# Another order of projection tiles and attention steps in the front of an attention and expert kernel, with smaller changes to its stores, waits and buffers

### Which function is being tuned?

```python
h = layernorm(x)
q, f, v = silu(h @ Wq), h @ Wf, h @ Wi              # 16 heads of 128
g = log_sigmoid(f);  k = 1 - exp(g)
H_t = H_{t-1} * exp(g_t)[:, None] + outer(k_t, v_t)   # per head, 128 x 128
o_t = (q_t / sqrt(128)) @ H_t
x1 = x + (rms_norm(o) * g_weight) @ Wo
y = layernorm(x1)
e = argmax(softmax(y @ gate_w.T));  p = its probability   # 2 experts
out = x1 + p * ((silu(y @ w_gate[e].T) * (y @ w_up[e].T)) @ w_down[e].T)
```

### What was edited?

The order of a head's tiles in heads 1 to 12 becomes Q Q Q Q F V F V F V F V, where it was Q Q Q Q F F F F V V V V. One step A, one B and one C, of three successive groups, now stand together behind four tiles of a head: the second Q and the first three V. The outputs of the last head stay in SBUF for all four slices. In the routing stage there are four tiles of x, where there were three, the rank step is after the fourth column block, and the waits for the last stores of normalized rows move behind the barrier, to GpSimd. The zero block is written later, and the second group of row tiles waits for its loads step by step.

```diff
-                quanta += [("Q", h, s) for s in range(NSL)] + [("F", h, s) for s in range(NSL)]
-                quanta += [("V", (h - 1) // 4 + 1, 4 * ((h - 1) % 4) + s) for s in range(NSL)]
+                quanta += [("Q", h, s) for s in range(NSL)]
+                for s in range(NSL):
+                    quanta += [("F", h, s), ("V", (h - 1) // 4 + 1, 4 * ((h - 1) % 4) + s)]
...
-        late = [slot0[12] + i for i in (0, 2, 4, 8, 10)]
-        late += [slot0[h] + i for h in (13, 14, 15) for i in (0, 1, 4, 5)]
-        late += [len(quanta) + i for i in range(6)]
+        turn_at = [slot0[h] + i for h in range(1, 12) for i in (1, 5, 7, 9)]
+        turn_at += [slot0[12] + i for i in (0, 2, 5, 7, 9, 11)]
+        turn_at += [slot0[h] + i for h in (13, 14, 15) for i in (0, 1, 4, 5)]
+        turn_at += [len(quanta) + i for i in range(6)]
         at_slot = {}
         for g in range(4 * NH):
-            if g < 44:
-                b0 = slot0[g // 4 + 1] + 3 * (g % 4)
-                at = (b0, b0 + 2, b0 + 4)
-            else:
-                at = late[g - 44:g - 41]
+            at = turn_at[g:g + 3]
...
-            at_home = (4 * (NH - 1), 4 * (NH - 1) + 1)
+            at_home = tuple(range(4 * (NH - 1), 4 * NH))
...
-                for r in range(PD // 128):
-                    sy.dma_start(out=x1_d[4 * T + 512 * r:4 * T + 512 * (r + 1), :].rearrange(
-                        "(p c) d -> p (c d)", c=4), in_=czero).then_inc(s_c2, 16)
...
                     sy.wait_ge(s_oe, g + 1)
+                    if g == 4:
+                        for r in range(PD // 128):
+                            sy.dma_start(out=x1_d[4 * T + 512 * r:4 * T + 512 * (r + 1), :].rearrange(
+                                "(p c) d -> p (c d)", c=4), in_=czero).then_inc(s_c2, 16)
...
-                        if g >= 3:
+                        if g >= 3 and g not in at_home:
                             s_.wait_ge(s_ost[g % 3], 16 * len([k for k in range(g % 3, g, 3) if k not in at_home]))
                         s_.wait_ge(s_pC, g + 1)
-                        to = osl01[g % 4][:, (NH - 1) * 512:NH * 512] if g in at_home else osb[g % 3][:]
+                        to = osb[g % 3][:]
+                        if g in at_home:
+                            to = osl01[g % 4][:, (NH - 1) * 512:NH * 512] if g % 4 < 2 else olast[g % 4 - 2][:]
...
-            xt = [Ep(nc.sbuf_tensor(f"xt{i}", [128, H], F32)) for i in range(3)]
+            xt = [Ep(nc.sbuf_tensor(f"xt{i}", [128, H], F32)) for i in range(4)]
...
-                    if i + 3 < CH:
+                    if i + 4 < CH:
                         sy.wait_ge(s_nd, i + 1)
-                        sy.wait_ge(s_x1[i % 3], 16 * (i // 3 + 1))
-                        load_x(i + 3)
-                for j in range(2):
-                    sy.wait_ge(s_xlst[j], 16 * (CH // 2))
+                        sy.wait_ge(s_x1[i % 4], 16 * (i // 4 + 1))
+                        load_x(i + 4)
...
-                        if db == 2 and i >= 1:
+                        if db == 3 and i >= 1:
                             rank(i - 1)
...
                 g.wait_ge(s_idx, 1)
+                for i in range(2):
+                    g.wait_ge(s_xlst[i], 16 * (CH // 2))
...
-                    sy.dma_start(out=xs[:, j * H:(j + 1) * H], in_=xsT_d[j]).then_inc(s_xld, 16)
+                    sy.dma_start(out=xs[:, j * H:(j + 1) * H], in_=xsT_d[j]).then_inc(s_xld[(0, 0, 0, 1, 1, 1, 2, 2, 3)[j]], 16)
...
-                    if gi == 1:
-                        t.wait_ge(s_xld, 16 * n_t[1])
                     for ch in range(NCH):
                         for loc, (f, tl, off, w, first, last) in enumerate(gsteps[gi]):
+                            if gi == 1 and ch + f == 0:
+                                t.wait_ge(s_xld[loc], 16 * w)
```

More of the change, by code:

```diff
@@ L192, in build_program @@
         osl01 = [xb[:, 8192 * i:8192 * (i + 1)] for i in (2, 3)]
+        olast = [wo_scope.enter_context(nc.sbuf_tensor(f"olast{i}", [128, 512], BF16)) for i in range(2)]
         with ExitStack() as ph:
@@ L589, in front_vector @@
                 sc.then_inc(s_gw, 1)
-        s_xt = [sem("s_xt0"), sem("s_xt1"), sem("s_xt2")]
+        s_xt = [sem(f"s_xt{i}") for i in range(4)]
         s_prep = sem("s_prep")
@@ L607, in build_program @@
         s_tab = sem("s_tab")
-        s_x1 = [sem("s_x1a"), sem("s_x1b"), sem("s_x1c")]
+        s_x1 = [sem(f"s_x1{i}") for i in "abcd"]
         s_xlst = [sem("s_xlst0"), sem("s_xlst1")]
@@ L660, in load_o @@
                 def load_o(s):
-                    sy.dma_start(out=osl2[s][:], in_=o_s[s]).then_inc(s_osl[s], 16)
+                    sy.dma_start(out=osl2[s][:, 0:(NH - 1) * 512],
+                                 in_=o_s[s][:, 0:(NH - 1) * 512]).then_inc(s_osl[s], 16)
                 def load_x(i):
-                    sy.dma_start(out=xt[i % 3][:], in_=x_tm[i * 128:(i + 1) * 128, :]
-                                 ).then_inc(s_xt[i % 3], 16)
+                    sy.dma_start(out=xt[i % 4][:], in_=x_tm[i * 128:(i + 1) * 128, :]
+                                 ).then_inc(s_xt[i % 4], 16)
                 sy.dma_start(out=gdt[:], in_=grep[0]).then_inc(s_gd, 16)
@@ L669, in route_sync @@
                 load_x(1)
-                sy.dma_start(out=xt[2][:], in_=grep[1]).then_inc(s_gd, 16)
+                load_x(2)
+                sy.dma_start(out=xt[3][:], in_=grep[1]).then_inc(s_gd, 16)
                 for s in range(2, NSL):
@@ L676, in route_sync @@
                         sy.wait_ge(s_nb, 1)
-                        load_x(2)
+                        load_x(3)
                     sy.wait_ge(s_xl, i + 1)
@@ L681, in route_sync @@
                     sy.dma_start(out=x1_d[512 * i:512 * (i + 1), :].rearrange("(p c) d -> p (c d)", c=4),
-                                 in_=xt[i % 3][:]).then_inc(s_x1[i % 3], 16)
-                    if i + 3 < CH:
+                                 in_=xt[i % 4][:]).then_inc(s_x1[i % 4], 16)
+                    if i + 4 < CH:
                         sy.wait_ge(s_nd, i + 1)
-                        sy.wait_ge(s_x1[i % 3], 16 * (i // 3 + 1))
-                        load_x(i + 3)
-                for j in range(2):
-                    sy.wait_ge(s_xlst[j], 16 * (CH // 2))
+                        sy.wait_ge(s_x1[i % 4], 16 * (i // 4 + 1))
+                        load_x(i + 4)
             def route_scalar(s_):
@@ L696, in prep @@
                         s_.wait_ge(s_ssq, s)
-                    s_.activation(osq[:], osl2[s][:, :], AF.Square).then_inc(s_prep, 1)
+                    sq = s_.activation(osq[:, 0:(NH - 1) * 512], osl2[s][:, 0:(NH - 1) * 512], AF.Square)
+                    tail = osl2[s][:, (NH - 1) * 512:NH * 512] if s < 2 else olast[s - 2][:]
+                    sq = s_.activation(osq[:, (NH - 1) * 512:NH * 512], tail, AF.Square)
+                    sq.then_inc(s_prep, 1)
                 prep(0)
@@ L712, in route_scalar @@
                         s_.wait_ge(s_xlst[i % 2], 16 * (i // 2))
-                    s_.activation(xlt[i % 2][:], xt[i % 3][:], AF.Identity, scale=rlt[:, i:i + 1],
+                    s_.activation(xlt[i % 2][:], xt[i % 4][:], AF.Identity, scale=rlt[:, i:i + 1],
                                   bias=nbt[:, i:i + 1]).then_inc(s_xl, 1)
@@ L737, in route_vector @@
                 v.wait_ge(s_gd, 48)
-                v.tensor_tensor(gdt[:], gdt[:], xt[2][:], ALU.subtract)
+                v.tensor_tensor(gdt[:], gdt[:], xt[3][:], ALU.subtract)
                 v.memset(cntb[:, 0:1], 0.0)
@@ L743, in route_vector @@
                 for i in range(CH):
-                    x1 = xt[i % 3]
+                    x1 = xt[i % 4]
                     c = slice(i, i + 1)
                     v.wait_ge(s_r3, i // 4 + 1)
-                    v.wait_ge(s_xt[i % 3], 16 * (i // 3 + 1))
+                    v.wait_ge(s_xt[i % 4], 16 * (i // 4 + 1))
                     for db in range(4):
@@ L836, in route_tensor @@
                         for k in range(NK):
-                            mm = t.matmul(pw[gd % 6][:], osl2[s][:, k * 512 + tc:k * 512 + tc + 128],
+                            ok = osl2[s][:, k * 512 + tc:k * 512 + tc + 128]
+                            if s >= 2 and k == NH - 1:
+                                ok = olast[s - 2][:, tc:tc + 128]
+                            mm = t.matmul(pw[gd % 6][:], ok,
                                           wod[db][:, k * 512:(k + 1) * 512],
@@ L867, in build_program @@
         s_xst = [sem("s_xst0f"), sem("s_xst1f")]
-        s_xld = sem("s_xld")
+        s_xld = [sem(f"s_xld{i}") for i in range(4)]
         s_ws = [sem(f"s_ws{i}") for i in range(NSLOT)]
@@ L1057, in experts_pool @@
                     table_rows(u)
-                for i in range(3):
-                    g.wait_ge(s_x1[i], 16 * len(range(i, CH, 3)))
+                for i in range(4):
+                    g.wait_ge(s_x1[i], 16 * (CH // 4))
                 gather_weights(1)
```

### What did one profiled run look like?

How to read it: one execution, slowest core, us unless ns; L and a number is a source line. 1 busy time by engine, 2 the same in 40 slices (tenths; PEclk the granted TensorE clock), 3 DMA queues, 4 the chain that set the end, 5 groups by cost and what they waited for, 6 DMA issues and landing times.

```text
span 4156.8 us, 60203 instructions; the slowest of 8 cores (4130.3 to 4156.8 us)
## 1 busy us (share of the span) xinstructions
PE 3894.5 (94%) x22735; PEld 2067.0 (50%) x22944; DVE 1443.2 (35%) x2952; ACT 1076.3 (26%) x1444; POOL 481.3 (12%) x541
## 2 busy tenths in 40 slices
PE   6999999868959999999999999799999999999998
PEld 2444444433424444444444444456565756566564
DVE  6655555556641212212112122122323232332323
ACT  3544544542211000000000000222232322232232
POOL 1000000000013111111111111211111111111112
PEclk9999999979979999999999999899999999999999
DMA  8313133236669999899999889998777777777776
GB/s 140 44 31 53 31 52 52 54 80 188 160 166 195 190 173 178 157 167 164 157 166 156 152 153 177 189 212 147 138 133 134 140 132 134 139 131 136 139 131 167
DMA packets 93880, 564.88 MB, mean 136 GB/s; under 512 B 12144, under 2 KB 20336, under 8 KB 35328
## 3 DMA queue, kind: packets, MB, share of 16 engines
q0 software_dynamic: 73520, 489.95, 66.7%
q1 hardware_dynamic: 20080, 71.08, 6.3%
HBM read 950.45 MB, written 57.46 MB: 242 GB/s over the span
## 4 chain that ended last, share of the span: by engine, by line
PE 80%; DMA 7%; DVE 5%; DVEq 2%; issue 2%; ACT 2%; another core or an unknown queue 0%; POOL 0%; SPq 0%; ACTq 0%; POOLq 0%
PE pg L1258 23%; PE pu L1264 23%; PE py L1286 22%; PE pp L350 7%; DMA x_d<-xt 4%; PE pp L342 3%; DVE fA L546 1%; DVEq L580 1%; DMA o_s<-osb 1%; DVE fw L552 1%; DVE hbb L581 1%; DMA ctabs<-ctab 1%; DVE fu L541 1%; DMA xb<-x_fm 1%; DVEq L542 1%
## 5 line engine op out<-in xcount | busy, mean ns | idle before, releaser
L1258 PE MATMUL pg<-xs,wslt 128*128 128x512 bf16 (+1 forms) x4096 | 827.2, 355 | 24.4 <-DMA xs<-xsT_d 12.3
L1264 PE MATMUL pu<-xs,wslt 128*128 128x512 bf16 (+1 forms) x4096 | 818.0, 353 | 0.0
L1286 PE MATMUL py<-wslt,hb 128*128 128x512 bf16 x3504 | 773.4, 379 | 5.1 <-DVE yac L1210 0.9
L1196 DVE TENSOR_TENSOR hb<-tmp,pu 128x512 bf16<-128x512 bf16 (+3 forms) x384 | 204.3, 532 | 1640.6 <-PE pu L1264 1580.1
L1010 POOL DMA_INDIRECT wslt<-wall,idxw x384 | 360.0, 937 | 2432.8 <-PE pu L1264 1466.8
L1139 ACT ACTIVATE tmp<-pg 128x512 bf16<-128x512 f32 (+3 forms) x384 | 181.1, 472 | 1716.9 <-PE pg L1258 1630.5
L1258 PEld LDWEIGHTS pg<-xs,wslt 128*128 128x128 bf16 x4096 | 400.4, 98 | 400.8 <-issue 37.8
L1264 PEld LDWEIGHTS pu<-xs,wslt 128*128 128x128 bf16 x4096 | 401.3, 98 | 375.6 <-issue 2.4
L1210 DVE SCALAR_TENSOR_TENSOR yac<-py,tabu,yac 128x512 f32<-128x512 f32 x544 | 408.6, 751 | 498.4 <-PE py L1286 496.5
L1286 PEld LDWEIGHTS py<-wslt,hb 128*128 128x128 bf16 x3584 | 349.9, 98 | 420.0 <-issue 1.4
L1122 ACT COPY wp<-wslt 128x2048 bf16 x192 | 355.1, 1896 | 409.5 <-PE py L1286 347.1
(11 more groups left out here) (142 smaller groups left out, 2432.8 us busy)
## 6 DMA issues: line engine op xcount, KB each, us to landing
xt<-x_tm SPq DMA_DIRECT2D x16, 1024.0 KB, 7.8
x_d<-xt SPq DMA_DIRECT2D x16, 1024.0 KB, 14.6
xb<-x_fm POOLq DMA_DIRECT2D x16, 512.0 KB, 43.4
wod<-wi POOLq DMA_DIRECT2D x4, 2048.0 KB, 19.8
wqb<-wq POOLq DMA_DIRECT2D x16, 512.0 KB, 6.0
wfb<-wf POOLq DMA_DIRECT2D x16, 512.0 KB, 9.8
xln_d<-xlt SPq DMA_DIRECT2D x16, 512.0 KB, 8.7
o_s<-osb SPq DMA_DIRECT2D x62, 128.0 KB, 2.0
```

Of the source, the lines that this page charges most:

```text
L1196: v.tensor_tensor(hb[:, c0:c0 + w * 128], tmp4[n % 2][:, 0:w * 128], pu[n % 2][:, 0:w * 128], ALU.mult).then_inc(s_hm, 1)
L1258: mm = t.matmul(pg[n % 2][:, 0:w * 128], wt[:, k * 128:(k + 1) * 128], xs_of(k, off, w), start=(k == 0), stop=(k == NK - 1))
L1264: mm = t.matmul(pu[n % 2][:, 0:w * 128], wt[:, H + k * 128:H + (k + 1) * 128], xs_of(k, off, w), start=(k == 0), stop=(k == NK - 1))
L1286: mm = t.matmul(py[y % 4][:], hb[:, h0:h0 + 128], wt[:, c * 512:(c + 1) * 512], start=(c == 0), stop=(c == FC - 1))
```

### What were the times without the change?

| what | value |
|---|---|
| time, median of 3 runs | 4172.27 us (4154.6 to 4455.63) |
| the profiled execution: its time / span of its slowest core (core 4) | 4158.38 us / 4156.8 us |
| spans of the eight cores | 4130.3 to 4156.8 us, granted clock 0.975 to 0.978 |
| TensorE busy | 3894.5 us, 94% |
| VectorE / ScalarE / GpSimd busy | 35% / 26% / 12% |
| front, 200 to 800 us: TensorE busy in each 200 us | 185.1, 186.5, 183.5 us; clock 1.00, 0.99, 0.98 |
| ScalarE SiLU of a Q tile / table load, mean | 598 ns / 1283 ns |
| last projection matmul of the front ends | about 895 us |
| first matmul after the first barrier | 940.3 us |
| DMA engines' busy share, 905 to 935 us / 945 to 955 / 955 to 970 | 0.98 to 1.03 / 1.01 / 0.89 |
| routing loop's first addition of x on VectorE | 974.9 us |
| last matmul of the routing stage | 1212.4 us |
| first matmul of the second group of row tiles | 2617.1 us, after a wait of 12.3 us for the loads of `xs` |

### What did the forecast say?

TensorE was taken to bound the kernel almost everywhere, so the change acts only where it waits. Front +32 us and gains -28 gave about 4 over the profiled 4158, near 4160, shaded to 4155 us; range 4105 to 4195.

### Faster or slower?

Slower: a run takes 0.68% more time than it did.

The changed kernel is slower: 1.0068 of the time before, 95% interval [1.0041, 1.0094] (medians of 15 runs: 4164.4 us before, 4191.84 us after). Of 4164.4 us that is about 28 us. The profiled execution has spans of 4149.4 to 4176.8 us.

A forecast was written before the change was run, and what follows sets the result against it.

The forecast's parts named there:

- slack on ScalarE may take some of the loss: Attention front: spare time on ScalarE absorbs a little of its loss, so the forecast goes from near 4160 to 4155 us.
- ScalarE takes F0 late, TensorE waits 4.9 us and 0.7 at the next turn, against 3.3 before: Attention front: ScalarE, blocked at the fourth query tile, starts the first forget tile late; waits 5.6 us a head, before 3.3.
- the size of the front's loss, +32 us: Attention front: +23 us of waits and +15 of slow clock over ten heads, -6 for heads 1 and 12.
- head 1, which doesn't block: Attention front, head 1: no block at the fourth query tile; heads 1 and 12 together -6 us.
- ten heads with the long wait: Attention front: longer TensorE waits cost +23 us, slow clock in the 31 matmuls behind them +15, about 1.5 a head.
- head 12, which doesn't block: Attention front, head 12: no block at the fourth query tile; heads 1 and 12 together -6 us.
- The gains, -28 us: Outside the front's loss: first barrier about 5 us earlier, x tile and ranks -13, expert-group switch -7, zero block -3.
- The first barrier can come about 20 us earlier: Routing start: the last head's stores leave the barrier, but full DMA engines let routing start only about 5 us earlier.
- the fourth x tile and the later ranks: Routing loop: no store-then-load chain lets VectorE fall behind TensorE; most of 15.6 us comes back, say -13.
- The later zero block: Kernel start: the zero block no longer competes with the first x loads, -3 us.
- The alternative that the waits close up: Attention front: its waits vanish instead of growing, all terms point down, and the time comes to 4100 us.
- The alternative of 7 us a head more: Attention front: every head's wait also stretches the following turns and halves the clock longer, giving 4230 us.

### Why was the prediction wrong?

The change made the kernel 0.68% slower ([0.41, 0.94]%), about 28 us. The prediction was 4155 us, a gain of 0.4% over the 4172 us then known. It had named the mechanism and sized the front's loss too low: its terms, +32 and -28, added up to a loss of 4 us, and a last step, that slack on ScalarE may take some of the loss, turned that into a gain. So it came out on the wrong side of zero.

**The main cause**, shown by three runs, is the new order of tiles and attention steps together with a ring of eight query buffers. Step C, which frees the buffer of the fourth query tile, now stands two projection tiles behind that tile. ScalarE works through its list in order, sits idle for 10.15 us, and starts the first forget tile late; TensorE then waits 5.3 us for VectorE in each of ten heads, and the clock is low behind the wait. With a ninth buffer and nothing else changed, those waits fall from 48.0 to 5.1 us (200 to 700 us of one core) and the kernel takes 0.9845 of the time before instead of 1.0068. With the old order and all the rest of the change, it takes 0.9929. In the kernel before, a ninth buffer changes nothing (1.0007 [0.9973, 1.0040]). The Trainium skill, PSUM — Partial Sum Buffer, section Engine vs sequencer instructions, says that ScalarE's queue is strictly first in, first out; by that rule the forget tile must sit behind the blocked query tile, and the trace agrees: its matmuls start at 498.6 us and last 3.6, and ScalarE's first look at it is at 508.1.

**The step "ScalarE takes F0 late, TensorE waits 4.9 us and 0.7 at the next turn, against 3.3 before"** held: the wait measures 5.3, the second doesn't appear.

**The step that failed is the size of the front's loss, +32 us, and the shading of it downwards.** Measured on the mean of the cores it is +48 against the kernel before, and +55 against the kernel that has the rest of the change with the old order; on the six cores without the extra loss told below it is +42 and +50. By parts, from the ends of TensorE's projection tiles on one core, against the kernel before with a ninth query buffer (old order, 50.4 us a head, as in the kernel before):

| part of the front | predicted | measured |
|---|---|---|
| head 1, which doesn't block | -3 | +2.2 (52.1 us for 49.9) |
| ten heads with the long wait | +23 wait, +15 clock | +43.4 (54.7 us a head for 50.4) |
| head 12, which doesn't block | -3 | -2.5 (48.6 for 51.1) |
| the last three heads | none | +6.6 (131.6 for 125.0) |

So three terms were short. The first is the clock. In a head the added wait is 2.0 us (5.3 for 3.3) and the slow clock 2.3: behind the wait the attention steps take 2.26 us instead of 1.33, and the tile on the mean 1.4 more than 3.46. The prediction took 1.5 us, from 31 matmuls that took 8.88 us behind a wait of 3.16 in the kernel before. It left out the attention steps ahead of them, which took 2.36 us instead of 1.33 at that very place. Over the five such waits of the kernel before on one core (3.10 to 3.17 us), steps and tile together cost 2.0 us on the mean, nearly what they cost behind a wait of 5.3. The second is a wait for the value weights, which was overlooked: the next group's first V tile comes three tiles sooner behind the last one that frees the buffer, and the load of the weights doesn't fit (5.9 us in two waits on that core, 4.8 of them in head 1). The third is the last three heads, where the keys and scaled queries are wanted one step earlier: TensorE waits for `ecC` and `qe` (2.6 and 10.9 us) and 5.6 for `hbb`, in place of 15.7 for `hbb`. That is half of the 6.6 us; the other half was not taken apart.

```profile
PE sp L365 <- DVE qe L505: 10.9, 5, 2.2
PE op L390 <- DVE hbb L583: 5.6, 3, 4.4
PE tp L361 <- ACT ecC L412: 2.6, 5, 0.8
```

(waits of TensorE in the changed kernel, core 4, 775 to 936 us.) Two cores of the profiled execution lost some 20 us more in the front, at a clock of 0.81, and more than half of the executions that the ratio rests on have cores at a lower clock than the rest; by an estimate given in the last section that is about 11 of the 28 us, and it was in no term of the prediction.

**The gains, -28 us, were right in sum** (0.9929 of 4151.5 us is -29.5), but not term by term. The figures that follow compare the mean of the cores before with the kernel that has the old order and the rest of the change, one profiled execution each; over the whole span these two differ by 37 us, more than the ratio says, so the terms are good to a few us only. "The first barrier can come about 20 us earlier", of which about 5 were to be left for the start: there the first matmul behind the barrier comes 37.0 us after the last projection instead of 43.9, but the first addition of x only 3 us sooner after it (74.2 for 77.6). In the changed kernel almost nothing of it is left: 42.7 us to that matmul, 77.5 to the addition. In the changed kernel the profile puts the wait at that place down to GpSimd's queue, which had issued the last two Wo loads; that it is these loads was not tested. The routing stage with its second barrier lost 15 us (261.1 to 246.1 from the first addition of x to the first transpose), where 13 was forecast for the fourth x tile and the later ranks. From there to the second group's first matmul it is 1362.3 us instead of 1375.4, a gain of 13 where 7 was forecast; on core 2 the wait for `xs` went from 17.5 to 5.1 us in the changed kernel. The later zero block gave 7 us instead of 3 (the first query tile's SiLU starts at 64.0 us instead of 70.7 on core 4), and with the new order the wait for the value weights took about as much back.

**The alternative that the waits close up** did not happen in this kernel, but it is what the ninth buffer makes of it: 4094 us against 4151.5 in the same comparison. **The alternative of 7 us a head more**, in which the wait stretches the following turns too, did not happen either: a head takes 4.3 us more, and the turn behind the long one has no wait.

What the clock's part is worth is shown less well. With 22 unused matmuls in each long wait the clock is 1.00 throughout and the tile behind it at 3.63 us, but the time, 1.0049 [1.0005, 1.0092], doesn't differ from the changed kernel's by more than the interval, as part of the saving turned into a wait at the next step. The Trainium skill, TensorE: Matmul & The Clock Gate, section HAM oscillation — how this bites in real kernels, describes a loop whose waits make each pass start at the low clock, so that the price is paid once a pass; the trace agrees, with one slow tile behind each of the long waits.

### What carries over to other kernels?

When work is reordered, go through every ring of buffers and ask which step frees the slot that the moved work needs, and where that step now stands in the list of the engine that must wait for it. An engine that works in order passes such a block on to everything behind it, so the wait shows on another engine, under another name: here TensorE waited for VectorE, and the cause was a wait of ScalarE on TensorE. One wait of 5 us cost more than two of 1.7, since behind it the clock was low; and whoever reads the price of a low clock from a trace should count everything from the wait to the return of the full clock, the short matmuls too. A forecast that is the difference of two sums of 30 us should not be shaded towards the side that its own terms don't favour.

### What did the runs show of the hardware?

Waits of 1.5 to 2.0 us of TensorE between steps, twice a head, left the granted clock at 1.00 over 200 to 700 us; one wait of 5.3 us a head brought it to 0.94 on the mean, 0.59 of 2.4 GHz over 520 to 525 us, just behind one of them. With the wait filled by matmuls that nobody needs it was 1.00. Waits of 3.10 to 3.17 us, in the last three heads of the kernel before, already slowed what came behind them: attention steps of 1.6 to 2.4 us instead of 1.33, and 16 matmuls of 512 columns in 4.0 to 5.5 us instead of 3.46.

In the changed kernel's profiled execution core 2 (and core 3 likewise) stood at 0.81 for more than 100 us, which is neither of the two levels, with 16 matmuls of 512 columns at 4.2 us instead of 3.46:

```profile
275.00:300.00 25.00, 25.00 (x128) 11.40 (x126) 4.92 (x14) 6.42 (x10) 0.00 (x0) 0.81 0.02 6
...
330.00:360.00 30.00, 30.00 (x152) 13.83 (x151) 4.21 (x11) 9.78 (x16) 0.00 (x0) 0.81 0.12 23
```

These cores ended the front at 959 and 955 us where the other six did at 933 to 941. The Trainium skill, TensorE: Matmul & The Clock Gate, section Seeing it yourself, names a state of 13/16 of the full clock, 1.95 GHz, for dies with three or more cores in dense matmuls. The level agrees with 0.81. That only two cores of the die stood at it, while the other two were at 0.95 (250 to 400 us), as with the long waits alone, and what set it off, no run here explains.

It belongs to the changed kernel's time all the same. Of the 11 executions behind its ratio, six have cores with a clock of 0.961 to 0.965 over the whole span, and in those the kernel takes 4192 us in the median; in the other five, with no core under 0.968, it takes 4172.6. All eleven together have a median of 4184.1, so an estimate of what these cores add to the time is 11 us. In the executions behind the ratios of the experiments, for the kernel before, of the two kernels with a ninth buffer and of the one with the old order, no core is under 0.971.
